# Two first token blocks in turn on each projection weight, the output weight in four pieces, the second ternary weight summed during the projections

## What was changed

The order of the groups becomes a list: q of block 0, q of block 1, k of 0, v of 0, k of 1, v of 1, then the blocks one by one as before. The norm of block 1 stands before the first groups, with its token tiles in a ring of seven in the space of the third weight. The slots of conversions, maxima, scales, sums and tasks are set anew. `load_w` loads one quarter of a weight at a time, and the four quarters of the output weight are asked for four slots apart (82, 86, 90, 94), with their maxima between slots 87 and 99. The loads and sums of `w_proj` move from the attention to slots of the projections, with one buffer in place of two.

```diff
-def g0(b):
-    return 24 * b if b < 4 else 96 + 16 * (b - 4)
+GROUPS = [(b, kind, j) for kind, b in (("q", 0), ("q", 1), ("k", 0), ("v", 0), ("k", 1), ("v", 1))
+          for j in range(8)]
+GROUPS += [(b, kind, j) for b in range(2, 8) for kind in ("qkv" if b < 4 else "kv") for j in range(8)]
 def ln_slot(b):
-    return 9 if b == 1 else g0(b - 1) - 3
+    return 29 if b == 2 else FIRST_OF[b - 1] - 3
 def nat_slot(n):
-    return 11 + 4 * n
+    return 17 + 15 * n // 4
+def natp_slot(n):
+    return nat_slot(n) + 2
 def rb_slot(k):
-    return 28 + 16 * k
+    return 33 + 15 * k
 def task_slot(j):
-    return 29 + 16 * (j // 9) + 16 * (j % 9) // 9
+    return 34 + 15 * (j // 9) + 15 * (j % 9) // 9
-CONV = {0: (8, 12), 1: (12, 16), 5: (16, 20), 6: (20, 24)}
-CONV.update({7 + q: (24 + 3 * q, 27 + 3 * q) for q in range(8)})
-CONV.update({100 + 3 * q: (48 + q, 49 + q) for q in range(16)})
-WABS = {1: (1, 0), 2: (1, 1), 4: (2, 0), 5: (2, 1)}
-WSC = {4: 1, 7: 2, 97: 3}
-MAXROWS = {5: 1, 8: 2, 101: 3}
+CONV = {0: [8, 9, 10, 11], 1: [12, 13, 14, 15]}
+for q in range(32):
+    CONV.setdefault(8 + 3 * q // 7, []).append(16 + q)
+for q in range(16):
+    CONV[105 + 3 * q] = [48 + q]
+WABS = {1: (1, 0), 2: (1, 2), 3: (1, 4), 4: (1, 6), 6: (2, 0), 7: (2, 2), 8: (2, 4), 9: (2, 6)}
+WALL = {5: 1, 10: 2, 100: 3}
+MAXROWS = {10: 1, 15: 2, 107: 3}
+WSC = {7: 1, 13: 2, 104: 3}
...
-            def load_w(i):
-                if i == 2:
-                    sp.wait_ge(s_xtfree, 4)
-                for p in range(4):
+            def load_w(i, p):
...
-                if i == 82:
-                    sp.wait_ge(s_mm, 80)
-                    load_w(3)
+                for p in range(4):
+                    if i == 82 + 4 * p:
+                        sp.wait_ge(s_mm, 80)
+                        load_w(3, p)
...
             stats_rows(0)
             max_rows(0)
+            stats_rows(1)
             for g in range(NG):
...
+            ln_x2(0, 7)
+            for t in range(4):
+                bn_tile(1, t)
             w_max_all(0)
-            ln_x2(0, 7)
             w_scales(0)
+            ln_rows(1)
...
-                if s < 512 and s % 16 == 12:
-                    abs_sum_p(s // 16)
```

More of the change, by code:

```diff
@@ L34 @@
 SQK, SV = 96, 64
-def g0(b):
-    return 24 * b if b < 4 else 96 + 16 * (b - 4)
-def group(g):
[L42 to L46, removed]
+GROUPS = [(b, kind, j) for kind, b in (("q", 0), ("q", 1), ("k", 0), ("v", 0), ("k", 1), ("v", 1))
+          for j in range(8)]
+GROUPS += [(b, kind, j) for b in range(2, 8) for kind in ("qkv" if b < 4 else "kv") for j in range(8)]
+VCOUNT = [sum(kind == "v" for b, kind, j in GROUPS[:g]) for g in range(NG + 1)]
+FIRST_OF = [[g for g in range(NG) if GROUPS[g][0] == b][0] for b in range(8)]
+END_OF = [[g for g in range(NG) if GROUPS[g][0] == b][-1] + 1 for b in range(8)]
+def group(g):
+    return GROUPS[g]
 def qk_before(g):
-    if g < 96:
-        return 16 * (g // 24) + min(g % 24, 16)
-    return 64 + 8 * ((g - 96) // 16) + min((g - 96) % 16, 8)
+    return g - VCOUNT[g]
 def v_before(g):
-    return g - qk_before(g)
+    return VCOUNT[g]
 def ln_slot(b):
-    return 9 if b == 1 else g0(b - 1) - 3
+    return 29 if b == 2 else FIRST_OF[b - 1] - 3
 def nat_slot(n):
-    return 11 + 4 * n
+    return 17 + 15 * n // 4
+def natp_slot(n):
+    return nat_slot(n) + 2
 def sc_slot(k):
@@ L147, in build_nc @@
     XT = ring("XT", 131072, 3, 2048, F32, 4)
-    XTOK = ring("XTOK", 155648, 2, 1024, F32, 4)
+    XTOK = at("XTOK", 155648, [128, 1024], F32)
+    NATP = at("NATP", 159744, [128, 1024], F32)
     BC = at("BC", 163840, [128, 1024], F32)
@@ L158, in build_nc @@
     CT = at("CT", 198656, [128, 512], F32)
-    XTOK0 = ring("XTOK0_", 65536, 2, 1024, F32, 4)
+    XTOK0 = ring("XTOK0_", 65536, 7, 1024, F32, 4)
     NAT = at("NAT", 200704, [128, 1024], F32)
@@ L172, in build_nc @@
     O = at("O", 143360, [128, 32768], F16)
-    NATP = ring("NATP", 200704, 2, 1024, F32, 4)
     XB = ring("XB", 49152, 3, 1024, F32, 4)
@@ L280, in build_nc @@
     s_small, s_bv, s_v = sem("s_small"), sem("s_bv"), sem("s_v")
-    s_xtok = [sem(f"s_xtok{i}") for i in range(2)]
-    s_xtok0 = [sem(f"s_xtok0_{i}") for i in range(2)]
+    s_xtok, s_xtok0 = sem("s_xtok"), [sem(f"s_xtok0_{i}") for i in range(7)]
     s_xT = [sem(f"s_xT{i}") for i in range(3)]
@@ L285, in build_nc @@
     s_nat, s_rpst = sem("s_nat"), sem("s_rpst")
-    s_natp = [sem(f"s_natp{i}") for i in range(2)]
+    s_natp = sem("s_natp")
     s_rbp, s_rb = sem("s_rbp"), sem("s_rb")
@@ L335, in load_xtok @@
                 n = 4 * b + t
-                if n >= 4:
-                    sp.wait_ge(s_xtfree, n - 1)
                 r = (b % 4) * 512 + t * 128
-                buf, done = (XTOK0, s_xtok0) if n in (2, 3) else (XTOK, s_xtok)
-                sp.dma_start(out=buf[n % 2], in_=x_h[b // 4][r:r + 128, :]).then_inc(done[n % 2], 16)
+                if 1 <= n < 8:
+                    buf, done = XTOK0[n - 1], s_xtok0[n - 1]
+                else:
+                    buf, done = XTOK, s_xtok
+                    if n >= 8:
+                        sp.wait_ge(s_xtfree, n)
+                sp.dma_start(out=buf, in_=x_h[b // 4][r:r + 128, :]).then_inc(done, 16)
             def load_xT(b, hf):
@@ L348, in load_xT @@
                              in_=src.rearrange("(c p) t -> p c t", p=128)).then_inc(s_xT[q % 3], 16)
-            def load_w(i):
-                if i == 2:
-                    sp.wait_ge(s_xtfree, 4)
-                for p in range(4):
[L354 to L357, removed]
+            def load_w(i, p):
+                src = wT_h[i][p * 256:(p + 1) * 256, :]
+                sp.dma_start(out=W[i % 3][:, p * 2048:(p + 1) * 2048]
+                             .rearrange("p (c e) -> p c e", e=1024),
+                             in_=src.rearrange("(c p) e -> p c e", p=128)).then_inc(s_wl[i][p], 16)
             def load_nat(n):
@@ L364, in load_nat, with load_natp @@
                 sp.dma_start(out=NAT, in_=wfc_h[n * 128:(n + 1) * 128, :]).then_inc(s_nat, 16)
+            def load_natp(n):
+                if n > 0:
+                    sp.wait_ge(s_absp, n)
+                r, c = n // 4, n % 4
+                sp.dma_start(out=NATP, in_=wpj_h[r * 128:(r + 1) * 128, c * 1024:(c + 1) * 1024]
+                             ).then_inc(s_natp, 16)
             def load_task(j):
@@ L430, in _ @@
             load_xT(0, 1)
-            load_w(0)
+            for p in range(4):
+                load_w(0, p)
+            for t in range(4):
+                load_xtok(1, t)
+            load_xT(1, 0)
             sp.dma_start(out=BV, in_=bv_h).then_inc(s_bv, 16)
             sp.dma_start(out=NAT[0:16, :], in_=v_h).then_inc(s_v, 16)
-            load_w(1)
-            load_w(2)
+            load_xT(1, 1)
+            for p in range(4):
+                load_w(1, p)
+            sp.wait_ge(s_xtfree, 8)
+            for p in range(4):
+                load_w(2, p)
             for i in range(NG + 4):
-                for b in range(1, 8):
+                for b in range(2, 8):
                     s0 = ln_slot(b)
-                    if i == max(s0 - 12, 0):
-                        load_xtok(b, 0)
-                        load_xtok(b, 1)
+                    for t in range(4):
+                        if i == s0 - 16 + 3 * t:
+                            load_xtok(b, t)
                     if i == s0 - 6:
-                        load_xtok(b, 2)
-                        load_xtok(b, 3)
                         load_xT(b, 0)
@@ L463, in _ @@
                         load_nat(n)
+                    if i == natp_slot(n) - 3:
+                        load_natp(n)
                 if i == 154:
@@ L484, in _ @@
             sp.wait_ge(s_mm, NG)
[L486 to L491, removed]
             load_q(1)
@@ L497, in _ @@
                     load_q(u + 1)
-                if u < 16:
-                    load_natp(2 * u)
-                    load_natp(2 * u + 1)
                 if qt == 3 and pc < 7:
@@ L508, in _ @@
                         load_v(pc + 1, p)
-                if u == 17:
+                if u == 1:
                     sp.wait_ge(s_rp, 1)
@@ L621, in max_rows @@
                 pe.wait_ge(s_mx, i + 1)
+                if i == 1:
+                    pe.wait_ge(s_fv, 1)
                 if i == 2:
@@ L634, in scale_rows @@
                 if k == 0:
-                    pe.wait_ge(s_fv, 1)
+                    pe.wait_ge(s_wsc, 3)
                 else:
@@ L648, in _ @@
             max_rows(0)
+            stats_rows(1)
             for g in range(NG):
                 b, kind, j = group(g)
-                if g == 10:
+                if g == 3:
                     pe.wait_ge(s_v, 16)
-                    pe.wait_ge(s_wsc, 3)
+                    pe.wait_ge(s_wsc, 1)
                     for dc in range(8):
@@ L658, in _ @@
                     last.then_inc(s_fvp, 1)
-                for c in range(1, 8):
```

(68 more changed lines are left out.)

## The computation

```python
x = x + attn(layernorm(x), Wq, bq, Wk, bk, Wv, bv, Wo, bo)
x = x + ffn(layernorm(x), fast_b, w_fc, w_proj, u, v, gate)
# x: (4, 4096, 1024), 16 heads of 64
def attn(x, ...):
    Q, K, V = proj(Wq, bq), proj(Wk, bk), proj(Wv, bv)
    logits = einsum('bhqd,bhkd->bhqk', Q, K) / 8
    out = einsum('bhqk,bhkd->bhqd', sin(30 * logits), V)
    return einsum('bsd,ed->bse', out, Wo) + bo
def bitlinear(x, w):                  # the ternary weights, w_fc and w_proj
    scale = clip(mean(abs(w), axis=1), 1e-5)
    return x @ (clip(round(w / scale), -1, 1) * scale).T
def ffn(x, ...):
    r = maximum(bitlinear(x, w_fc) + gate * (x @ v.T @ fast_b.T @ u.T), 0)
    return bitlinear(r * r, w_proj)
```

## Baseline

| | |
|---|---|
| time, median of 3 runs | 2963.61 us (2957.4 to 3036.68) |
| profiled execution | 2937.62 us |
| its span, slowest core | 2936.1 us |
| cores' spans | 2921.3 to 2936.1 us |
| cores' granted clock, mean | 0.974 to 0.983 |
| first group's first matmul | 47.7 us |
| first matmul of the attention | 718.2 us |
| TensorE busy | 2669.9 us (91%) |
| VectorE busy | 2034.2 us (69%) |
| ScalarE busy | 1652.5 us (56%) |

### Its profile

One profiled execution on the slowest core, in us unless ns is written; L12 is line 12 of the kernel. 1 busy time (PEld: TensorE's weight loads), 2 busy tenths in 40 slices (PEclk: granted clock), 3 DMA queues, 4 the chain that ended last, 5 costly groups with the idle time before them and its releaser, 6 DMA issues.

```text
span 2936.1 us, 45971 instructions; the slowest of 8 cores (2921.3 to 2936.1 us)
## 1 busy us (share of the span) xinstructions
PE 2669.9 (91%) x16032; PEld 1290.3 (44%) x16032; DVE 2034.2 (69%) x1915; ACT 1652.5 (56%) x2000; POOL 159.0 (5%) x94
## 2 busy tenths in 40 slices
PE   3799999898888888888888888899999999999999
PEld 1344444343444444444444444444444444444444
DVE  5775768785999999999999999897812311311321
ACT  4643444444999999999999999543301300310310
POOL 0110111110000000000000000251000000000000
PEclk8778999999999999999999999999999999999999
DMA  7346777657231313120202010355511211211200
GB/s 255 112 149 204 224 223 215 209 177 204 60 94 37 94 37 94 37 80 9 66 8 69 9 37 26 126 189 180 166 65 58 72 72 44 72 72 44 72 29 29
DMA packets 185742, 295.11 MB, mean 101 GB/s; under 512 B 14240, under 2 KB 121760, under 8 KB 184880
## 3 DMA queue, kind: packets, MB, share of 16 engines
q1 hardware_dynamic: 185520, 292.16, 32.1%
HBM read 219.75 MB, written 72.36 MB: 99 GB/s over the span
## 4 chain that ended last, share of the span: by engine, by line
PE 46%; DVE 23%; issue 15%; ACT 7%; DMA 5%; DVEq 4%; SPq 1%; ACTq 0%; POOL 0%; POOLq 0%
DVE LO L1113 17%; PE psa L848 15%; PE psa L820 6%; PE psa L821 6%; ACT SIN L1342 5%; PE psa L689 4%; PE psa L691 4%; PE psa L682 2%; PE psa L684 2%; PE psa L713 2%; DMA TC<-wfcT 1%; DMA PW<-wprojT 1%; PE psa L723 1%; DVEq L959 1%; DVE TPJb L1020 1%
## 5 line engine op out<-in xcount | busy, mean ns | idle before, releaser
L1113 DVE SCALAR_TENSOR_TENSOR LO<-SIN 128x3072 f16<-128x3072 bf16 x342 | 1119.8, 3342 | 11.1 <-ACT SIN L1342 11.1
L1342 ACT ACTIVATE SIN<-psa,wk 128x1024 f32<-128x1024 f32 x1024 | 1050.2, 1137 | 27.3 <-PE psa L713 12.2
L713 PE MATMUL psa<-QS,KS 128*64 128x512 f16 x4096 | 554.3, 382 | 80.4 <-ACT SIN L1342 70.7
L848 PE MATMUL psa<-TPJb,R 128*128 128x512 bf16 x1920 | 419.8, 379 | 0.0
L713 PEld LDWEIGHTS psa<-QS,KS 128*64 128x64 f16 x4096 | 258.0, 109 | 312.0 <-issue 211.5
L820 PE MATMUL psa<-X2T,TFC 128*128 128x512 bf16 x1024 | 388.0, 379 | 0.4 <-DMA TFC<-tfc_d 0.4
L821 PE MATMUL psa<-X2T,TFC 128*128 128x512 bf16 x1024 | 387.9, 379 | 0.0
L723 PE MATMUL psa<-LO,VS 128*64 128x512 f16 x2048 | 286.4, 381 | 91.5 <-DVE LO L1113 90.8
L689 PE MATMUL psa<-XP,W 128*128 128x512 f16 x768 | 307.8, 401 | 15.2 <-DVE W L960 8.8
L691 PE MATMUL psa<-XP,W 128*128 128x512 f16 x768 | 307.4, 400 | 0.0
L723 PE MATMUL psa<-SIN,VS 128*64 128x512 bf16 x2048 | 299.8, 390 | 0.0
(11 more groups left out here) (128 smaller groups left out, 2332.9 us busy)
## 6 DMA issues: line engine op xcount, KB each, us to landing
TFC<-tfc_d SPq DMA_DIRECT2D x32, 1024.0 KB, 5.3
NAT<-wfc SPq DMA_DIRECT2D x32, 512.0 KB, 5.8
k_d<-HL SPq DMA_DIRECT2D x64, 256.0 KB, 4.0
v_d<-VHL SPq DMA_DIRECT2D x32, 512.0 KB, 5.2
TC<-wfcT SPq DMA_DIRECT2D x64, 256.0 KB, 4.1
KS<-k_d SPq DMA_DIRECT2D x64, 256.0 KB, 4.4
VS<-v_d SPq DMA_DIRECT2D x32, 512.0 KB, 6.0
NATP<-wproj SPq DMA_DIRECT2D x32, 512.0 KB, 5.2
```

What stands on the lines that cost most here:

```text
L713: last = pe.matmul(PS[2 * (s % 3) + hh][half * 64:(half + 1) * 64, :], lhsT=k_st(pc, kt, hh, half), rhs=QS[u % 2][:, hh * 512:(hh + 1) * 512],
L848: last = pe.matmul(PS[3 + n % 3], lhsT=r2(hl, f)[:, tt * 128:(tt + 1) * 128], rhs=TPJ[f][:, eh * 512:(eh + 1) * 512], start=(k == 0 and hl ...
L1113: ve.scalar_tensor_tensor(LO[g % 2][:, 0:n], sin_hi(g, 0, n), -CAV, SIN[g % 3][:, 0:n], ALU.mult, ALU.add).then_inc(s_lo, 1)
L1342: ac.activation(out=SIN[s // 3 % 3][:, (s % 3) * 1024:(s % 3 + 1) * 1024], in_=PSA[:, (s % 3) * 1024:(s % 3 + 1) * 1024], func=AF.Sin, sca ...
```

## Forecast, written ahead of the run

The prediction took TensorE to set the projections' pace and VectorE's low parts to bind the attention. Gains of 35 (slot 48), 4 (output weight) and 5 us (sums) made 44: 2920 us, range 2893 to 2951.

## Measured

Run time stayed within half a per cent, down by 0.49%.

| | before | changed |
|---|---|---|
| time, median of 5 runs | 2963.61 us | 2944.34 us |
| ratio, 95% interval | | 0.9951 (0.993 to 0.9972) |
| profiled execution | 2937.62 us | 2944.07 us |
| its span, slowest core | 2936.1 us | 2942.5 us |
| cores' granted clock, mean | 0.974 to 0.983 | 0.962 to 0.968 |

The change is 0.5% faster, about 14.5 us (0.0049 of 2963.61), where 44 were forecast. The time lies in the forecast range; the gain is a third of the forecast one. Medians and ranges can hold executions in which one die was disturbed; ratios leave these out. A low part is VectorE's instruction in the attention that makes the low halves of three steps' sines; its first start marks where the attention begins.

A forecast was written before the change was run, and what follows sets the result against it.

The forecast's parts named there:

- Two blocks on each weight: Early projections: each weight feeds sixteen groups instead of eight, hiding the next conversion; slot 48 near 253 us, 35 gained.
- the second block's statistics: Start of the projections: they now stand before the first group, a cost taken as 3 to 4 us.
- The 288: Time in us at which slot 48, the fourth block's centring on GpSimd, came in the profile before the change.
- the 0.81 clock: Projections up to about 270 us: the gain to slot 48 is 20 us if this granted clock stays, 50 if it goes.
- The output weight in pieces: Projections near 500 to 600 us: should save about 4 us of idle TensorE.
- The sums' removal: Attention, where VectorE's low parts bind: sums of absolute values leave; about 5 us gained, not the 40 of ScalarE's work.
- The strongest way to the other side: Early groups: packed conversions and the maxima wait chain VectorE to TensorE, low clock lengthens; time ends near 2985 us.
- VectorE's 84 us of work for 22 groups: First 22 groups of the projections: VectorE's work, some 84 us, is nearly as long as their matmuls.

## Review

### Why the prediction was only right in its direction

The main cause of the measured outcome has two parts. The new order brings the projections' slot 48 (48 of their 160 groups) forward by 17.5 us, half of what was forecast: it takes away TensorE's early idle time (24.4 to 9.1 us) but not the low granted clock, 0.87 up to there in both kernels. And the sums of absolute values that left the attention save 8.7 us there but delay the projections by about 15, so that they cost more than they bring. With the sums alone put back into the attention the kernel took 0.9914 of the time before, with them moved 0.9954, on one chip. Of the 29 us that are missing from the forecast 44, by the medians of the cores, some 15 are the first part's, 11 the second's, and 3 the output weight's.

- *Two blocks on each weight gain 35 us up to slot 48, which comes at 253 instead of 288 us.* Right for the waits: the starved stretch and the 10 us wait for a maximum are gone, and the second block's statistics cost 3.8 us at the start, as forecast (3 to 4). The size failed: the gain was 17.5 us (276.1 to 258.6 on the chip where both were profiled), 20.1 with the sums put back. The 35 stood midway between the clock staying and going, and TensorE's own time for these 48 groups fell by only 6 us (204.3 to 198.4, worked out from the medians). The 288, too, was off: it came from one core of one profiled execution of 2937.62 us, with a clock of 0.81 up to 270 us and 1.00 from there to 440, and the gain was set against a median of 2963.61. Between that execution and the changed kernel's first profile the gain was 27 us, so its size differs from execution to execution.
- *The gain depends on whether the 0.81 clock goes, 20 or 50 us.* It did not go, and the gain came out near the lower end. What it would be if the clock rose in the changed kernel alone no run shows. With the projections fed zeros, where both kernels have 1.00 from 240 to 300 us, it was 12.2 us (269.2 to 257.0, medians of the cores), so a high clock in both does not enlarge it.
- *The output weight in pieces saves 4 us.* No such gain is to be seen: with the sums put back, slot 48 to the attention takes 454.4 us against 455.7 before. The idle time near 500 to 600 us that it was to save stood in the profile with clock 1.00; at a clock of 0.89 TensorE had none from 480 to 700 us there before (busy 220.00 of 220 us, core 1). The pieces were not run by themselves.
- *The sums' removal gains 5 us, not 40.* Right for the attention: VectorE binds there, it idled 6 us in the first half and idles none now, and the attention is 8.3 us shorter. But the step counted only what the sums left behind. In the projections it added 16 MB of loads (32 of 512 KB) and 40 us of ScalarE's work (32 sums of some 1.25 us) and had no term for them. This is the step that failed in its mechanism: stores of the first ternary weight landed at 6.6 us, against 5.1 with the sums put back, evictions came late, TensorE idled 19.3 instead of 11.0 us between slot 48 and the attention, and the projections lost about 15 us, net 6 to 12 us on the wrong side. That the moved sums are the loss is shown by putting them back; whether the loads or ScalarE's time weigh more is open.
- *The strongest way to the other side, VectorE chaining TensorE in the early groups.* It did not come: from 60 to 120 us TensorE was busy 55.88 of 60 us, against 43.81 before, with VectorE's time about the same (41 against 40 us). The forecast called VectorE's 84 us of work for 22 groups nearly as long as their matmuls; at its own 0.2155 us these take 76, so the work was longer, and at the clock of 0.81 shorter (94). The rows, before and then changed, give the length, the busy time of TensorE, its weight loads, VectorE, ScalarE and GpSimd (with instructions), the clock, the share of the DMA engines and GB/s:

```profile
60.00:120.00 60.00, 43.81 (x161) 19.33 (x160) 39.96 (x92) 44.80 (x74) 0.00 (x0) 0.74 0.31 104
```
```profile
60.00:120.00 60.00, 55.88 (x238) 24.87 (x238) 41.01 (x80) 48.12 (x82) 4.81 (x4) 0.85 0.32 110
```

That the time fell inside the forecast range is in part luck: the range was wide enough for a third of the gain.

The clock played another part than the forecast gave it. With zeros and the clock near 1.00 before took 2921.7 us and the change 2931.85: the change is slower. At the clock that real data get, 0.87 to 0.90, TensorE's own time seems to cover about half of the delay: the moved sums put the attention's start back by 15 us with data (710.5 to 725.7) and by 29 with zeros (684.0 to 712.9, medians of the cores), and TensorE's idle time between slot 48 and the attention grows by 8 us with data and by 19 with zeros. The two runs with zeros stood on two chips, so the share is not shown.

### What to carry to other kernels

Moving work off a saturated stage has a price where it lands: read the destination's DMA queue and landing times, not only its engines' busy share. A profile whose own time stands 1% off the timed median may be another regime; take lengths of stages from an execution whose time is that of the runs. When TensorE's clock may differ from run to run, feed the stage zeros once: it shows which waits the slow clock hides.

### What the runs showed of the hardware

The granted clock in the projections depends on the data. From 240 to 300 us it was 0.87 in the kernel before with real data and 1.00 with zeros, on one chip and with the same instructions. 0.81 is a third value beside 0.50 (1.2 GHz) and 1.00 (2.4 GHz): with real data stretches of 0.81 and 1.00 alternate while TensorE is busy without a gap (the changed kernel had 1.00 from 240 to 250 us and 0.81 from 280 to 290). The Trainium skill, "TensorE: Matmul & The Clock Gate", section "Seeing it yourself", tells of a limiter that takes a die to 13/16 of the clock once three of its cores run dense matmuls, and that all-zero operands don't trip it. The value 0.81 and the zeros agree; that it takes three cores no run here tests. The same section has the limit hold while the load lasts, and the traces differ: the clock returned to 1.00 again and again under unbroken load, and in the first profile of before it stayed at 1.00 from 270 to 440 us under equally dense matmuls. Dense matmuls of the feed-forward stage, too, ran at 1.00 on all eight cores from 2300 to 2900 us, in the kernel before and in the changed one. What sets the clock there no run here shows.
